# Two transposed and two plain attention scores in every slot, 128-row expert tiles, and a new slot table

## The diff under test

Each slot now has two transposed scores and two plain ones, each kind in a pair of PSUM banks of its own (psT, psS). The plain ones run nine slots ahead of the transposed ones. The maxima go straight into the row that stands beside the queries, and the row in rounded form and its remainder are made by two reductions. The expert tiles have 128 rows, 23 for two sequences, three in a window and eight windows as before; one copy brings both weight matrices and the biases of a tile, and a window's loads wait until the output of the window two before has been taken. The queries of the last head group are kept aside and split later. The slots of nearly all other steps change; the windows start one group of slots later.

```diff
-    TW = 2 * P
+    TW = P
     TILES = 4 * T // TW + E - 1
...
+    WIN = 3
+    WINDOWS = -(-TILES // WIN)
...
+        QW = sb("QW", [P, NT, G, DH])
...
+        XT = sb("XT", [P, 2, WIN, C])
+        MX = sb("MX", [P, 2, WIN, TW])
+        H1 = sb("H1", [P, 4, NF, TW])
+        YT = sb("YT", [P, 2, WIN, C])
...
+        WB = sb("WB", [P, 2 * WIN, 2 * F + NF + C])
...
-        TILE_USES = [(3.5, "window", "x"), (4, "first", "h0"), (4, "first", "h1"), (5, "second", "h0"), (5, "second", "h1")]
...
+        TILE_USES = [(3, "first", "x"), (5.5, "first", "h"), (5.5, "second", "h"), (5.5, "third", "h")]
...
-        FIRST_WINDOW = 10
+        FIRST_WINDOW = 11
...
+        psT, psS = psB[:, 0:2, :], psB[:, 2:4, :]
+        LEAD, LAG, LAG_V = 6, 3, 6
...
+                if w >= 2:
+                    sp.wait_ge(y_taken.sem, y_taken.at(w - 2, 1))
+                for n in members(w):
+                    i = n % TILES
+                    both = sp.value_load(TMAP[i:i + 1, group % 2:group % 2 + 1], min_val=0, max_val=E * (BLOCKS - 1) - 1)
+                    blocks[n], expert_at = both >> 3, both & (E - 1)
+                    sp.dma_start(XT[:, w % 2, i % WIN, :], XS[group % 2].rearrange("(b p) n -> b p n", p=P)[blocks[n]]).then_inc(xt_in[w % 2], 16)
+                    sp.dma_start(WB[:, ring(n), :], WS[expert_at]).then_inc(w_in[ring(n)], 16)
...
+                act.activation(QW[:, :, :, :], heads(use(b, "q").bank)[:, :, LAST:H, :], ACT.Copy)
+                act.activation(QA[:, :, 0:LAST, 0:DH].bitcast(F32R), heads(use(b, "q").bank)[:, :, 0:LAST, :],
+                               ACT.Copy).then_inc(hi_ready.sem, 1)
+                act.wait_ge(hi_ready.sem, hi_ready.at(b, 2))
+                act.activation(QA[:, :, 0:LAST, DH:2 * DH], QA[:, :, 0:LAST, 0:DH], ACT.Copy).then_inc(hi_copied.sem, 1)
...
+            def split_q3(b):
+                if b > 0:
                     act.wait_ge(use(b - 1, "q2_3").full, use(b - 1, "q2_3").after)
...
-                act.activation(PT[:, (c % 2) * G + j:(c % 2) * G + j + 2, :], pair(n // 2), ACT.Exp,
+                act.activation(PT[:, (c % 2) * G + j:(c % 2) * G + j + 2, :], psT, ACT.Exp,
                                scale=SCALE).then_inc(t_taken.sem, 1)
...
+                for f in range(NF):
+                    last = act.activation(H1[:, n % 4, f, :], use(n, "h").bank[:, f * TW:(f + 1) * TW],
+                                          ACT.Gelu_apprx_tanh, bias=WB[:, ring(n), B1 + f:B1 + f + 1])
+                last.then_inc(use(n, "h").taken, 1)
...
-            def score(b, g, u, core):
-                c, j = divmod(u, G)
-                n = g * NT * G + u
-                if u == 0:
+            def score(b, i):
+                g, c, j = i // 8, i // 2 % NT, 2 * i % G
+                if i % 8 == 0:
+                    pe.wait_ge(use(b, f"kt{g}").taken, use(b, f"kt{g}").after)
                     pe.wait_ge(use(b, f"qt{g}").taken, use(b, f"qt{g}").after)
-                if n % 2 == 0 and u < 4 and core is not None:
-                    pe.wait_ge(t_taken.sem, t_taken.at(core, ((g - 1) % NG + 1) * NT * G // 2 - 1 + u // 2))
-                elif n % 2 == 0 and n > 2:
-                    pe.wait_ge(s_taken.sem, s_taken.at(b, n // 2 - 1))
-                r = slice(j * HW, j * HW + RS)
-                pe.matmul(pair(n // 2)[:, n % 2, :], chunk(Q1[r, g, :], c), KT[r, g, :],
-                          start=True, stop=True).then_inc(s_full.sem, 1)
+                if b + i > 0:
+                    pe.wait_ge(s_taken.sem, s_taken.at(b, i))
+                for h in range(2):
+                    r = slice((j + h) * HW, (j + h) * HW + RS)
+                    pe.matmul(psS[:, h, :], chunk(Q1[r, g, :], c), KT[r, g, :],
+                              start=True, stop=True).then_inc(s_full.sem, 1)
 
...
+                if b + i > 0:
+                    pe.wait_ge(t_taken.sem, t_taken.at(b, i))
+                for h in range(2):
+                    r = slice((j + h) * HW, (j + h + 1) * HW)
+                    pe.matmul(psT[:, h, :], chunk(KT[r, g, :], c), Q2[r, g % 2, :],
+                              start=True, stop=True).then_inc(t_full.sem, 1)
...
-                pe.wait_ge(w1_in[n % 4], landed(n))
-                for h in range(2):
-                    u = use(n, f"h{h}")
-                    pe.wait_ge(u.taken, u.before)
-                    for f in range(2 * h, 2 * h + 2):
-                        last = pe.matmul(u.bank[:, (f % 2) * TW:(f % 2 + 1) * TW], W1B[:, n % 4, f * P:(f + 1) * P],
-                                         MX[:, w % 2, i, :], start=True, stop=True)
...
+                pe.wait_ge(use(n - i, "x").taken, use(n - i, "x").after)
+                pe.wait_ge(w_in[ring(n)], landed(n))
+                u = use(n, "h")
+                pe.wait_ge(u.taken, u.before)
                 for f in range(NF):
-                    last = pe.matmul(chunk(psY, c), H1[:, n % 2, f, c * P:(c + 1) * P],
-                                     W2B[:, n % 4, f * P:(f + 1) * P], start=(f == 0), stop=(f == NF - 1))
-                if c == 1:
-                    last.then_inc(y_full.sem, 1)
-
...
-                    nxt = core if g + 1 < NG else tail
-                    if k < NT:
-                        if core is not None:
-                            for j in range(G):
-                                score_t(core, g, k, j)
-                            if k:
-                                times_v(core, g, k - 1)
-                        for i in range(2):
-                            tiles(n, s + i / 2, TILE)
-                            extras(s + i / 2, *now)
-                    else:
-                        if nxt is not None:
-                            for u in score_tiles(k):
-                                score(nxt, (g + 1) % NG, u, core)
-                        if k == 4:
-                            if core is not None:
-                                times_v(core, g, NT - 1)
-                        tiles(n, s, TILE)
-                        if k == 7 and core is not None:
-                            context(core, g)
-                        extras(s, *now)
-                        if k == 7 and nxt is not None:
-                            q2(nxt, (g + 1) % NG)
-                        tiles(n, s + 0.5, TILE)
-                        extras(s + 0.5, *now)
+                    b, i = at_slot(n, s - LAG)
+                    if b is not None:
+                        score_t(b, i)
+                    b, i = at_slot(n, s + LEAD)
+                    if b is not None:
+                        score(b, i)
+                    b, i = at_slot(n, s - LAG_V)
+                    if b is not None and i % 2 == 0:
+                        times_v(b, i // 8, i // 2 % NT)
+                    if k == 2 and core is not None:
+                        q2(core, g)
+                    if k == 5 and b is not None:
+                        context(b, i // 8)
+                    for at in (s, s + 0.5):
+                        tiles(n, at, TILE)
+                        extras(at, *now)
                     if n == 0 and s in SETUP:
...
-                dve.wait_ge(s_full.sem, s_full.at(b, n + 2))
-                dve.tensor_reduce(NM[:, c, g * G + j:g * G + j + 2], pair(n // 2), AX_X, ALU.max,
-                                  negate=True).then_inc(s_taken.sem, 1)
...
+            def maximum(b, i):
+                g, c, j = i // 8, i // 2 % NT, 2 * i % G
+                dve.wait_ge(s_full.sem, s_full.at(b, 2 * i + 2))
+                dve.tensor_reduce(QA[:, c, g * G + j:g * G + j + 2, RM], psS, AX_X, ALU.max).then_inc(s_taken.sem, 1)
 
             def maxima_beside_q(b, g):
 
                 own_m.begin(b, g)
                 dve.wait_ge(s_taken.sem, s_taken.at(b, (g + 1) * NT * G // 2))
                 hs = slice(g * G, (g + 1) * G)
-                own_m.link(dve.tensor_copy(QA[:, :, hs, RS].bitcast(F32R), NM[:, :, hs]))
-                dve.tensor_tensor(QA[:, :, hs, RS + 1], NM[:, :, hs], QA[:, :, hs, RS],
-                                  ALU.subtract).then_inc(m_ready.sem, 1)
+                own_m.link(dve.tensor_reduce(QA[:, :, hs, RS].bitcast(F32R), QA[:, :, hs, RM:RM + 1], AX_X, ALU.max, negate=True))
+                dve.tensor_reduce(QA[:, :, hs, RS + 1], QA[:, :, hs, RS:RM + 1:2], AX_X, ALU.add, negate=True).then_inc(m_ready.sem, 1)
...
+                if w >= 2:
+                    dve.wait_ge(y_out[w % 2], moved(w - 2))
+                dve.tensor_tensor(YT[:, w % 2, 0:size, :], psY[:, 0:size * C].rearrange("p (c n) -> p c n", n=C),
+                                  WB[:, w % 2 * WIN:w % 2 * WIN + size, B2:B2 + C], ALU.add).then_inc(y_taken.sem, 1)
 
...
-                    if nxt is not None:
-                        for u in score_tiles(k)[::2]:
-                            maximum(nxt, (g + 1) % NG, u)
-                        if k == 7:
-                            maxima_beside_q(nxt, (g + 1) % NG)
```

(64 more changed lines are left out.)

313 lines of the change are left out of this document (136 added, 177 removed), and 9 rows, old and new, of the table USES.

## What the kernel has to compute

```python
h = _layernorm(x, ln1_g, ln1_b)
q = (h @ Wq).reshape(Bb, Ss, H, Dh)
k = (h @ Wk).reshape(Bb, Ss, H, Dh)
v = (h @ Wv).reshape(Bb, Ss, H, Dh)
scores = jnp.einsum('bqhd,bkhd->bhqk', q, k) / jnp.sqrt(jnp.float32(Dh))
attn = jax.nn.softmax(scores, axis=-1)
ctx = jnp.einsum('bhqk,bkhd->bqhd', attn, v).reshape(Bb, Ss, Dd)
x = x + ctx @ Wo
m = _layernorm(x, ln2_g, ln2_b)
xt = m.reshape(-1, Dd)
probs = jax.nn.softmax(xt @ Wg, axis=-1)
wts, idx = jax.lax.top_k(probs, K)
wts = wts / jnp.sum(wts, axis=-1, keepdims=True)
h1 = jax.nn.gelu(jnp.einsum('td,edf->etf', xt, W1) + b1[:, None, :])
ye = jnp.einsum('etf,efd->etd', h1, W2) + b2[:, None, :]
sel = ye[idx, jnp.arange(T)[:, None], :]
moe_out = jnp.sum(wts[..., None] * sel, axis=1).reshape(Bb, Ss, Dd)
```

## Where the time went without the edit

| | |
|---|---|
| median of 3 runs | 1102.88 us (1097.76 to 1104.57) |
| the profiled execution | 1096.18 us, its span 1094.5 us |
| granted TensorE clock in it, mean | 0.894 of full speed |
| PE busy | 867.6 us (79%) |
| DVE busy | 691.0 us (63%) |
| ACT busy | 573.9 us (52%) |
| POOL busy | 434.4 us (40%) |
| chain that ended last, by engine | PE 43%, DVE 30%, ACT 13%, POOL 7% |
| weight copies for the experts | 60 of 256 KB and 60 of 322 KB |

### One profiled run, no edit

The page is one execution under the profiler, slowest core; times in us unless marked ns, Lnnn a source line. Parts: engine busy times, 40 slices in busy tenths (PEclk is TensorE's granted clock), DMA queues, the critical chain, the costliest instruction groups (busy, mean ns, idle before and its releaser), DMA issues.

```text
span 1094.5 us, 15478 instructions
## 1 busy us (share of the span) xinstructions
PE 867.6 (79%) x5241; PEld 531.5 (49%) x5241; DVE 691.0 (63%) x1367; ACT 573.9 (52%) x832; POOL 434.4 (40%) x546
## 2 busy tenths in 40 slices
PE   2257898887888789998998899889988998847870
PEld 0133454444434455555564555555645565546760
DVE  3528666875788678757896787678965565331111
ACT  1124444443454377667766676577656676623430
POOL 4464232335433543353336733553365031044005
PEclk9576796778688899999999899999999999987995
DMA  7300231692000242213103422132024222316632
GB/s 206 119 10 1 87 97 44 217 347 71 1 1 1 66 132 63 65 56 100 37 13 99 128 63 76 57 90 66 11 80 142 64 87 77 109 45 202 196 116 62
DMA packets 113565, 95.88 MB, mean 88 GB/s; under 512 B 7200, under 2 KB 92879, under 8 KB 113487
## 3 DMA queue, kind: packets, MB, share of 16 engines
q1 hardware_dynamic: 109390, 86.50, 25.8%
q0 software_dynamic: 4096, 8.40, 2.4%
HBM read 55.53 MB, written 39.34 MB: 87 GB/s over the span
## 4 chain that ended last, share of the span: by engine, by line
PE 43%; DVE 30%; ACT 13%; POOL 7%; issue 5%; DMA 1%; SPq 1%; POOLq 0%; ACTq 0%; DVEq 0%
DVE NM L1387 16%; ACT PT L877 7%; PE psA L1168 7%; PE psV L1096 6%; PE psY L1179 6%; PE psB L1071 4%; PE psA L960 4%; PE psB L1086 4%; PE psA L1021 3%; PE psA L1006 2%; PE psA L966 2%; DVE QA L1395 2%; POOL YG L764 2%; ACT H L912 2%; DVE D L1329 1%
## 5 line engine op out<-in xcount | busy, mean ns | idle before, releaser
L1387 DVE TENSOR_REDUCE NM<-psB 128x2 f32<-128x1024 f32 x256 | 299.2, 1216 | 74.2 <-PE psB L1071 73.5
L877 ACT ACTIVATE PT<-psB 128x1024 f32<-128x1024 f32 x256 | 247.2, 1034 | 51.0 <-PE psB L1086 50.8
L1096 PE MATMUL psV<-PT,VA 128*32 128x512 f32 x1024 | 143.7, 635 | 0.0
L1179 PE MATMUL psY<-W2B,H 128*128 128x128 f32 x960 | 132.3, 285 | 6.9 <-DVE YT L1507 5.0
L1168 PE MATMUL psA<-MX,W1B 128*128 128x256 f32 x480 | 122.0, 399 | 8.1 <-ACT MX L900 5.7
L1179 PEld LDWEIGHTS psY<-W2B,H 128*128 128x128 f32 x960 | 118.1, 195 | 21.0 <-issue 16.0
L912 ACT ACTIVATE H<-psA,W2B 128x256 f32<-128x256 f32 x240 | 100.5, 470 | 47.3 <-PE psA L1168 45.9
L1071 PE MATMUL psB<-KT,Q 24*128 24x512 f32 x512 | 100.7, 524 | 30.9 <-DVE NM L1387 28.0
L1086 PE MATMUL psB<-Q,KT 32*128 32x512 f32 x512 | 97.3, 527 | 30.1 <-ACT PT L877 16.9
L1168 PEld LDWEIGHTS psA<-MX,W1B 128*128 128x128 f32 x480 | 88.3, 194 | 47.0 <-ACT MX L900 20.3
L764 POOL DMA_INDIRECT YG<-outs,IDX x64 | 62.5, 977 | 89.2 <-DMA outs<-YT 68.2
(11 more groups left out here) (197 smaller groups left out, 1420.5 us busy)
## 6 DMA issues: line engine op xcount, KB each, us to landing
W2B<-w_rows SPq DMA_DIRECT2D x60, 322.0 KB, 3.3
W1B<-w_split SPq DMA_DIRECT2D x60, 256.0 KB, 2.8
pairs<-XT SPq DMA_DIRECT2D x2, 4992.0 KB, 17.9
outs<-XT SPq DMA_DIRECT2D x2, 4992.0 KB, 32.6
XT<-pairs SPq DMA_DIRECT2D x60, 128.0 KB, 2.1
outs<-YT SPq DMA_DIRECT2D x60, 128.0 KB, 1.9
w_rows<-W2B SPq DMA_DIRECT2D x8, 322.0 KB, 2.9
X<-in_L_attn_x_dram SPq DMA_DIRECT2D x8, 256.0 KB, 2.9
```

The costliest lines, as they stand in the source:

```text
L877: act.activation(PT[:, (c % 2) * G + j:(c % 2) * G + j + 2, :], pair(n // 2), ACT.Exp, scale=SCALE).then_inc(t_taken.sem, 1)
L1096: last = pe.matmul(psV[r, :], VA[:, c, g * G + j, :], PT[:, (c % 2) * G + j, :], start=(c == 0), stop=(c == NT - 1))
L1179: last = pe.matmul(chunk(psY, c), H1[:, n % 2, f, c * P:(c + 1) * P], W2B[:, n % 4, f * P:(f + 1) * P], start=(f == 0), stop=(f == NF - 1))
L1387: dve.tensor_reduce(NM[:, c, g * G + j:g * G + j + 2], pair(n // 2), AX_X, ALU.max, negate=True).then_inc(s_taken.sem, 1)
```

## A guess before measuring

The prediction took PE to bound the kernel and summed 1103 - 45 (expert work in the core) - 5 (tail) - 20 (PE idle time won back by the new score order) = 1033 us, range 985 to 1080.

## Timing with the edit

Run time went down by 3.1%.

The changed kernel takes 1065.79 us (median of 4 runs, 1063.83 to 1067.48) against 1101.47 us for the kernel before in the same comparison (1097.76 to 1104.57). The ratio is 0.9685, with a 95% interval of 0.9662 to 0.9708: 35.7 us faster. The prediction was 1033 us, with a range of 985 to 1080. A run now and then falls into a slower state of the chip at a lower granted clock; such runs are left out of all ratios, and out of the time with a single gelu (one of its four runs took 1245.84 us at 0.551).

What follows compares the result with a forecast made beforehand.

Steps and rivals of the forecast that it cites:

- The step that PE bounds the kernel: In 400:600 PE is busy 183.06 of 200 us at clock 0.99, DVE 151.24, ACT 139.89, so PE bounds the kernel.
- The expert work: Both expert matmul groups on PE fall to 0.77, saving 31 + 28 = 59 us, 45 of them counted in the core.
- The reordering: In the core, mixing both score kinds in every slot wins back a quarter of PE's about 85 us idle: 20 us.
- That maxima and exponentials in separate halves cost waits: In the scores, DVE's maxima and ACT's exponentials in separate halves of a group had 74.2 and 51.0 us idle before them.
- More ACT work: In the experts, more and shorter gelu activations add about 10 to 20 us of ACT work, off the path.
- The rival: Single pairs of banks hold PE before every score, 0.3 us per slot, 77 us: about 1115 us; slower by over 1%: 0.07.
- The tail: After the last score, smaller tiles give some 14 us and the windows' later start takes back about 9, leaving 5.

## Afterwards

### Why the time came out as it did

The main cause of the 35.7 us is the new order of the scores together with what came with it, and not the smaller expert work that most of the forecast rested on. With the whole change but its tiles, that is with 256-row tiles as before, the kernel took 1079.0 us against 1098.8 (ratio 0.9815), 20 us of the gain. The 128-row tiles brought the other 14. Which part of the first 20 us is the order itself isn't shown, as the cast below went at the same time.

In what follows, the core is the stretch between the first and the last exponential of the scores, and the tail is what comes behind it. PE's time in it is told as work at the higher clock level, clock cost (what the lower level adds, an estimate that counts busy time at the lower level half as work and half as cost) and idle time, all from the profiled executions.

**The step that PE bounds the kernel.** The prediction read this from PE being busy 183.06 of 200 us at a clock of 0.99. What failed is the conclusion drawn from it, that a microsecond of PE work taken away in the core is a microsecond won. With a quarter of the expert matmuls left out, of groups that had been busy 254 us, the old kernel took 1095.9 us against 1098.8; the same in the changed kernel, out of 207 us, gave 1065.2 against 1065.8. Here is what it did to the six turns of the core from the third on, in us, beside what the 128-row tiles did there to the new order:

| | PE work | clock cost | PE idle | together |
|---|---|---|---|---|
| a quarter left out, old order | -33 | +31 | +16 | +14 |
| a quarter left out, changed kernel | -27 | +11 | +20 | +5 |
| 128-row for 256-row tiles, new order | -33 | +6 | +11 | -16 |

The clock and new idle time took back all of the first two, but only half of the third. So the price of a microsecond of PE work is not the same in the three kernels. That PE's work also moves its clock is shown by the reverse: 39 us of useless products put into the turns where the clock was at 0.76 and 0.84 raised it to 0.91 and 0.94. They cost 3 to 5 us by the medians, and each of the two times is known to some 3 us. In the second turn 23.5 us of them were paid for by 11.6 us of clock cost and 8.4 us of idle time.

**The expert work, priced at 59 us, 45 of them in the core.** The two expert groups lost 47 us of busy time. The whole tile change was worth 14 us, less than a third of the 50 that were forecast. Whether the lower count of columns or something else of the tile change paid in the core stays open. The other parts are a shorter turnaround (three psA banks of hidden results for a window in place of four, their gelus in one run). With a single gelu for each tile, 40 us less for ACT, the kernel gained about 8 us, so this turnaround counts, but its share in the 14 us was not isolated. In the two profiles 5 us of the difference lie in the first two turns, where no expert tile runs at all.

**The reordering, priced at 20 us, a quarter of PE's idle time.** That the size came out at 20 us is partly luck. The prediction took PE's idle time in the core for about 85 us; its own two stretches, 55 of 400 us, come to 114 over 830 us, and the trace has 106. And the way was only partly the forecast one: with the old tiles the core's idle time fell by 16 us and PE's work by 16, while the clock cost rose by 18. PE's time in the score matmuls fell by 12 us, from 197.9 to 185.6. In the changed kernel the transposed and the plain pair of a slot lie in different halves of PE's rows and often run at once: a pair of each kind starts at 522.88 us, and both are done after 0.50 us. The Trainium skill, "TensorEngine Tiling (Array Packing)", section "Key Properties", says that separate tiles of the array work independently and can multiply in parallel; the trace agrees. The kernel before had four score matmuls of one kind at once in many places, in 0.50 us too, so this overlap is mostly kept and not won. With only the order of the pairs swapped, so that both use the same rows, the score matmuls took 229.4 us and the kernel 1096.0, and 30 of the 35.7 us were gone. The prediction did not have this condition.

**The cast of the maxima, which the prediction did not price.** PE's largest wait in the core of the kernel before was for DVE to set the maxima beside the queries (first fence, the waits of PE in the core: us, times, longest). In the changed kernel it is gone, and waits of other kinds are in its place (second fence):

```profile
PE psA L960 <- DVE QA L1396: 40.3, 27, 5.4
PE psB L1071 <- DVE NM L1387: 23.9, 43, 1.7
PE psB L1086 <- ACT PT L877: 16.9, 41, 1.2
```

```profile
PE psB L1092 <- ACT PT L894: 24.2, 32, 1.2
PE psB L1076 <- DVE QA L1380: 21.7, 21, 2.5
PE psA L1169 <- ACT H L922: 15.6, 17, 1.3
PE psA L962 <- DVE ZA L1259: 13.1, 12, 3.4
```

The first row names the subtraction (L1396); the DVE cast of 128x16 (L1395) runs just ahead of it and makes up a part of the wait. Of this cast 25.3 us lay on the chain that ended last. The median of the casts was 0.18 us, but five of the 32 took between 3.36 and 4.83 us, and all 32 took 25.6. The two reductions that replace the cast and the subtraction behind it never took more than 0.19 us. They are also in the run with 256-row tiles, so they can have a share in the 20 us measured there: the casts took some 20 us more than 32 times their median (an estimate from 25.6 us and 0.18 us). No run replaced the cast alone, so how the 20 us divide between it and the order stays open.

**That maxima and exponentials in separate halves cost waits.** Much hung on the maxima in the old order, as the prediction had it: with each cut from 1216 to 684 ns the old order gained 48 us and the new one 27 to 29, and the two orders then lay 13 to 15 us apart in place of 35. The chain that ended last ran through the maxima for 16% of the span in the old order and for 4% with short ones. In the new order the maxima share the slots with the exponentials, but still cost something.

**More ACT work, priced at 10 to 20 us off the path.** ACT's busy time rose by 15 us, but not by the gelus, which took 102.3 us in place of 100.5. The exponentials took 14.6 us more.

**The rival, that single pairs of banks hold PE up by 0.3 us in each slot,** did not come: PE's idle time in the core went from 106 to 102 us, and in front of the score matmuls it stayed at 61 and 62 us.

**The tail, priced at 14 us for smaller tiles, less 9 for the later start.** It took 152.4 us before and 152.7 after. PE's work fell by 19 us there, but its idle time grew by 8 and the lower clock cost 11 more. Less work does count there: with a quarter of the expert matmuls left out the tail was 11 us shorter in the old kernel and 7 in the changed one. But every second window waited some 4 us for its rows, since a window's loads now start only when the output of the window two before has been taken. With the loads issued before the stores the tail took 146.1 us, and the kernel 1057.7. So the place of the loads behind the stores is the shown cause of at least 6 us of the missing tail gain. The 9 us for the later start of the windows are shown by no run.

The total was forecast as 70 us and came to half of that, in the range only because the range reached far up.

### What to carry to other kernels

A PE that is 90% busy isn't a bound that can be priced in microseconds of work. Here 27 to 33 us of work less in the core were worth nothing twice and 16 us once. Where PE's clock moves between two levels, look at the granted clock and at PE's idle time beside the busy share: work taken away may only let the clock fall or a wait grow. Test with one run that leaves work out and one that adds some, before a change is priced by it. When an order is changed, look whether matmuls that ran at once still do. Look for single instructions far above the median of their group, as a mean hides them. And a ring that frees all of a window at its end has to be read as a loop: output taken, stores, loads, landing.

### What the runs showed of the hardware

PE's clock fell inside the attention core also after a stretch with short gaps only. Stretches of the changed kernel around one fall, at 540.0 us (start and end, length, busy us and instructions of PE, PEld, DVE, ACT and POOL, granted clock, DMA share, GB/s):

```profile
526.00:533.00 7.00, 6.89 (x50) 4.26 (x48) 6.31 (x17) 3.49 (x4) 4.06 (x4) 1.00 0.00 0
533.00:540.00 7.00, 5.94 (x43) 3.49 (x41) 6.83 (x21) 4.16 (x6) 1.27 (x2) 1.00 0.09 26
540.00:546.80 6.80, 6.71 (x30) 4.11 (x31) 5.33 (x25) 4.31 (x8) 2.26 (x2) 0.50 0.60 199
```

From 533 to 540 PE was busy 5.94 of 7 us, and its longest pause was 0.70 us, between two score matmuls, in a wait for DVE; then it ran at 1.2 in place of 2.4 GHz for 6.8 us. The Trainium skill, "TensorE: Matmul & The Clock Gate", section "Why this matters for your kernels", advises against idle gaps between bursts of matmuls, because the clock drops back after them. The trace agrees in that PE had been idle for 1.06 of the 7 us ahead of this fall, yet no single pause in them was longer than 0.70 us. The kernel before had falls in its core as well, with 130 us at the lower level there.

Work added to PE was nearly free: 39 us of it cost 3 to 5, with the clock of the second turn at 0.91 in place of 0.76.

And a short DVE cast lasted as long as POOL's work beside it. In the kernel before (DVE first, then POOL):

```profile
365.27 4.83 DVE L1395 CAST QA<-NM 128x16 fp32r<-128x16 f32 x1
```

```profile
366.03 4.02 POOL L697 TENSOR_TENSOR EE<-EE 128x512 f32<-128x512 f32 x4
```

All six of the 32 casts that took over 0.5 us (0.81 to 4.83) ran beside this group of POOL and ended 0.04 to 0.05 us after it, while the median was 0.18 us. A reduction of the same shape took 0.18 to 0.19 us all 32 times in the changed kernel, 13 of them beside some work of POOL, though none beside this group.
